# Matmuls of ones in TensorE's pauses ahead of the gate projection, the down projection and the experts

**Profile.** One profiled execution on the slowest core, in us unless ns is written; L12 is line 12 of the kernel. 1 busy time (PEld: TensorE's weight loads), 2 busy tenths in 40 slices (PEclk: granted clock), 3 DMA queues, 4 the chain that ended last, 5 costly groups with the idle time before them and its releaser, 6 DMA issues.

```text
span 937.8 us, 13659 instructions
## 1 busy us (share of the span) xinstructions
PE 755.1 (81%) x4346; PEld 484.5 (52%) x4346; DVE 681.3 (73%) x1303; ACT 473.6 (50%) x824; POOL 261.4 (28%) x241
## 2 busy tenths in 40 slices
PE   5687887589999999999986973697999988998270
PEld 2455655445555555555553442554555554777160
DVE  4999999669889889998847479547888864334224
ACT  0021111258888887887852474246888852222220
POOL 0624625623545720044001565010000000000304
PEclk9899988799999999999997985799999999999785
DMA  8200101631223241101020002547211100000323
GB/s 276 96 28 19 45 1 45 213 105 56 80 69 104 71 141 37 32 31 38 26 85 6 1 0 89 180 143 261 67 57 55 52 1 1 1 1 15 111 91 98
DMA packets 52690, 66.26 MB, mean 71 GB/s; under 512 B 4320, under 2 KB 44480, under 8 KB 52128
## 3 DMA queue, kind: packets, MB, share of 16 engines
q1 hardware_dynamic: 51584, 63.54, 20.4%
q0 software_dynamic: 768, 2.10, 0.7%
q10 hardware_dynamic: 288, 0.00, 0.0%
HBM read 42.56 MB, written 19.92 MB: 67 GB/s over the span
## 4 chain that ended last, share of the span: by engine, by line
PE 53%; DVE 25%; ACT 10%; issue 7%; POOL 2%; DMA 1%; ACTq 0%; SPq 0%; POOLq 0%; DVEq 0%
PE psum L574 36%; PE psum L778 14%; ACT R L1142 5%; DVE R L246 4%; DVE R L1398 4%; DVE R L254 4%; ACT R L1027 3%; DVE small L1554 2%; PE psum L800 2%; DVE R L1624 1%; DVE R L1609 1%; POOL R L1955 1%; DVE X L1372 1%; DVE stats L1365 1%; DVE X L1360 1%
## 5 line engine op out<-in xcount | busy, mean ns | idle before, releaser
L1142 ACT ACTIVATE R<-R,negm 128x1024 f32<-128x1024 f32 (+4 forms) x256 | 213.3, 852 | 27.9 <-DVE negm L1470 15.5
L778 PE MATMUL psum<-ident_s,R 128*128 128x128 f32 x1344 | 191.7, 275 | 24.8 <-ACT R L1027 13.8
L1027 ACT ACTIVATE R<-psum 128x512 f32<-128x512 f32 (+3 forms) x275 | 140.3, 515 | 110.5 <-PE psum L574 84.0
L778 PEld LDWEIGHTS psum<-ident_s,R 128*128 128x128 f32 x1344 | 154.8, 141 | 72.8 <-ACT R L1142 45.8
L1483 DVE COPY R<-psum 128x512 f32<-128x512 f32 (+1 forms) x192 | 122.8, 640 | 3.2 <-PE psum L778 2.9
L574 PE MATMUL psum<-qks 96*128 96x512 bf16 (+3 forms) x384 | 115.1, 356 | 3.4 <-DVE R L1650 1.8
L574 PE MATMUL psum<-R,vst 128*32 128x512 f32 x768 | 102.1, 604 | 0.0
L1881 POOL COPY vst<-R 128x128 f32<-128x128 f32 (+2 forms) x64 | 18.0, 283 | 294.5 <-PE psum L574 232.0
L1473 DVE CUSTOM_DVE_ANT_0 R<-psum,R 128x1024 f32<-128x1024 f32 x64 | 77.9, 1220 | 19.9 <-issue 11.6
L574 PE MATMUL psum<-R 128*128 128x128 f32 (+2 forms) x448 | 84.1, 343 | 1.0 <-ACT R L1027 0.9
L574 PEld LDWEIGHTS psum<-qks 96*128 96x128 bf16 x384 | 32.3, 98 | 81.6 <-DVE negm L1473 51.7
(11 more groups left out here) (270 smaller groups left out, 1193.7 us busy)
## 6 DMA issues: line engine op xcount, KB each, us to landing
qks<-q_parts SPq DMA_DIRECT2D x64, 96.0 KB
qks<-k_parts SPq DMA_DIRECT2D x32, 192.0 KB
R<-in_ctxT SPq DMA_DIRECT2D x2, 2048.0 KB, 8.4
R<-in_W SPq DMA_DIRECT2D x2, 2048.0 KB, 11.0
qks<-k_parts SPq DMA_DIRECT2D x32, 96.0 KB
q_parts<-R SPq DMA_DIRECT2D x7, 384.0 KB, 2.6
R<-in_attn_mask SPq DMA_DIRECT2D x1, 2048.0 KB, 8.5
R<-in_ctx SPq DMA_DIRECT2D x1, 2048.0 KB, 8.2
```

The lines of the kernel that those rows point to most:

```text
L778: m = pe.transpose(ps[bank][:, k * P:k * P + P], prob_of(p, j)[:, (k0 + k) * P:(k0 + k) * P + P], ident[:])
L1027: return act.activation(o, i, ACT.Copy)
L1142: act.activation(prob_of(p, j)[:, 0:w], tneg[j % 4][:, 0:w], ACT.Exp, bias=negm[:, j % 4:j % 4 + 1], scale=-1.0).then_inc(sg("exped"), 1)
```

**Old kernel.**

- median of 3 runs: 937.82 us (936.55 to 938.99)
- the profiled execution: 939.63 us, its span 937.8 us
- TensorE matmul (PE) busy: 755.1 us, 81%
- TensorE weight load (PEld) busy: 484.5 us, 52%
- VectorE (DVE) busy: 681.3 us, 73%
- ScalarE (ACT) busy: 473.6 us, 50%
- GpSimd (POOL) busy: 261.4 us, 28%
- mean granted TensorE clock: 0.932 of full speed
- chain that ended last: PE 53%, DVE 25%, ACT 10%, issue 7%, POOL 2%

**Computes.**

```python
def _L0_ffn_ref(x, w_gate, w_up, w_down):
    x = act_qdq(x)                       # scale = max|x| / 32767 over the whole tensor
    up = act_qdq(x @ lpbq_dequant(w_up).T)
    gate = act_qdq(x @ lpbq_dequant(w_gate).T)
    sig = fixed_qdq_u16(jax.nn.sigmoid(gate))
    gate = act_qdq(gate * sig)
    o = act_qdq(gate * up)
    return o @ lpbq_dequant(w_down).T

def _L1_ffn_ref(inputs, Wr, br, W1, b1, W2, b2):
    ...
    expert_in = jnp.einsum('nd,nec->ecd', x, dispatch)
    h = jax.nn.relu(jnp.einsum('ecd,edf->ecf', expert_in, W1) + b1[:, None, :])
    eo = jnp.einsum('ecf,efd->ecd', h, W2) + b2[:, None, :]
    out = jnp.einsum('ecd,nec->nd', eo, combine)
    return out.reshape(B, T, D)

x = _layernorm(x + _L0_attn_ref(x, ...))
x = _layernorm(x + _L0_xattn_ref(x, ctx_1024, ...))
x = _layernorm(x + _L0_ffn_ref(x, ...))
x = _layernorm(x + _L1_attn_ref(x, ...))
x = _layernorm(x + _L1_xattn_ref(ctx_1024, x, ...))
x = _layernorm(x + _L1_ffn_ref(x, ...))
```

**Change tried.** A helper `busy(n, bank)` issues `n` float32 matmuls of the constant `ones` (128x128) by itself into the first 128 columns of a PSUM bank that nobody reads at that time. It is called six times in TensorE's program, with 142 matmuls in all, and TensorE gets one more wait (all gate and up chunks copied out) ahead of the fourth call. The other engines' programs are the same.

```diff
@@ -574,6 +574,11 @@
                 return pe.matmul(o, l, r, start=a, stop=z, skip_group_check=True)
 
 
+            def busy(n, bank):
+
+                for _ in range(n):
+                    mm(ps[bank][:, 0:P], ones[:], ones[:], True, True)
+
             pe.wait_ge(loaded["stage_a"], 64)
             pe.wait_ge(sg("consts_on_chip"), 1)
 
@@ -838,7 +843,10 @@
             weights_transposed(0, ((0, FC, KC), (1, FC, KC)))
             pe.wait_ge(sg("pass"), 2)
             project_all(wo0, "1")
-            ln_transposes(1)
+            ln_transposes(1, 0, QT)
+            busy(6, 4)
+            ln_transposes(1, QT, NT)
+            busy(5, 4)
 
 
             def amax_spread(n):
@@ -857,6 +865,7 @@
                 m.then_inc(sg("gu_ready"), 1)
 
             amax_spread(0)
+            busy(9, 4)
             for n in range(4 * FC):
                 if n == 2 * FC + 2:
                     amax_spread(1)
@@ -874,7 +883,10 @@
                 m.then_inc(sg("xproj_ready"), 1)
             pe.wait_ge(sg("sn_squared"), 1)
             mm(ps[7][:, 16:28], ones[:], small[:, 28:40], True, True).then_inc(sg("sn_summed"), 1)
+            pe.wait_ge(sg("gu_copied"), 4 * FC)
+            busy(46, 2)
             amax_spread(4)
+            busy(10, 2)
             for i in range(NT):
                 pe.wait_ge(sg("hq_ready"), i + 1)
                 wait(pe, sg("added_ffn"), i - 1)
@@ -1003,6 +1015,7 @@
                     m.then_inc(sg("h_ready"), 1)
 
             pe.wait_ge(loaded["moe_w"], 32)
+            busy(66, 5)
             rows_turned(0)
             rows_turned(1)
             hidden(0)
```

**Outcome.** Run time went down by 0.6%.

The changed kernel takes 933.32 us (median of 6 runs, 929.22 to 934.58) against 938.20 us for the kernel before in the same comparison (median of 6, 935.99 to 939.58). The ratio is 0.994, 95% interval 0.9924 to 0.9956. The profiled execution took 934.58 us, its span is 932.6 us, and the mean granted clock rose from 0.932 to 0.952.

The account below looks back on a forecast made before the run. TensorE was taken to bound all three stretches. Gate, down projection and experts, with the short matmuls, summed to 6.7 us; with 1 us expected lost to overruns it wrote 5.3 us, predicting 932.5 us, range 929.8 to 936.5.

Parts of the forecast that it names:

- The gate: Gate matmuls from 509.9 us: 3.7 us slow, 1.9 us back, plus 0.4 us from the short matmul ahead.
- the short matmul ahead of it: Short matmul just ahead of the gate's matmuls: 0.4 us back if the clock is already up.
- The down projection: Down projection from 594.1 us: 4.8 us slow, 2.4 us back, plus 0.4 us from the spread at 590.53.
- The experts: Expert stage from 895.73 us: 3.6 us slow, about 1.6 us back, because part is a VectorE copy.
- The copy of VectorE in it: Part of the experts' slow 3.6 us is a VectorE copy, so only about 1.6 us comes back.
- The overruns: Fillers still running when real work is due: the 66 up to 3 us late; 1 us lost in all.
- The strongest case that the prediction made against itself: Fillers at half clock throughout: 46 and 66 overrun by about 11 and 20 us, kernel about 960 us; slower given 0.06.

**Why the prediction was right, and what its sum missed.**

The forecast was 932.5 us, 5.3 us less; the time is 933.32 us, 4.9 us less by the medians of one comparison. The cause stated was the one that the chip shows: three long runs of real matmuls used to begin at a granted clock of 0.50 (1.2 GHz) after a pause and now begin at 1.00 (2.4 GHz), because matmuls of ones fill the pause and the clock rises under them. With the ones cut short ahead of the down projection and the experts, so that they ended 6.6 and 9.6 us before the next matmul, and left out ahead of the gate, the clock had fallen again to 0.50, the down projection took 23.21 us instead of 20.99, and the kernel took 939.20 us against 939.72 us for the one without ones. "TensorE: Matmul & The Clock Gate" of the Trainium skill says in Part 1, on the HAM clock gate, that the throttled state is the default and that activity releases it; with that the traces agree (0.50 at 576:578 and 1.00 from 580:582 on, under ones that run without a pause).

**The gate: predicted 1.9 us and 0.4 us for the short matmul ahead of it, which spreads a maximum over the partitions (the spread); measured 1.83 and 0.31.** The gate's 66 records take 27.97 us instead of 29.80, and they do so too in a kernel that has only the 20 ones ahead of the gate.

**The down projection: predicted 2.4 us and 0.4 us for the spread; measured 2.37 and 0.31.** Its 96 records take 20.99 us instead of 23.36, and the same 20.99 us in a kernel that has only the 56 ones around its spread.

**The experts: predicted 1.6 us; measured 1.36.** The stage, from the first row transpose to the end of the last matmul, takes 16.61 us instead of 17.97. The copy of VectorE in it keeps its 0.5 us, as was said, but the first pair of row transposes doesn't halve either: 0.68 us to 0.46. Nothing of it was given back to the transfers that bring the rows.

The sum of these was forecast as 6.7 us and measures 6.2 us (1.83 + 0.31 + 2.37 + 0.31 + 1.36). The forecast then took off 1 us for overruns and wrote 5.3 us, where 6.7 - 1 is 5.7: its 932.5 us doesn't follow from its own terms, which give 932.1.

**The overruns (ones that are still running when the real work is due): predicted 1 us lost; measured none.** This step failed. The spread starts 0.85 us after the 46 ones and the rows 1.63 us after the 66. A matmul of ones was priced at 0.28 us at full clock from four real ones that took 1.11 us, and at twice that at half clock. In the changed kernel 13 of them took 5.81 us at half clock (0.45 us each), and the other 33 of the group took 13.18 - 5.81 = 7.37 us (0.22 us each). So 46 took 13.18 us where 15.0 were forecast, 66 took 16.45 us where 18.5 to 20.5 were, and 10 took 2.40 us where 2.8 were. "FP8 and Floating Point Precision" of the Trainium skill, section TensorE Precision Notes, gives true FP32 four passes through the array; an estimate by that, 4 x 128 columns at one column a cycle of the 2.4 GHz of full clock, is 0.213 us, and the trace agrees with its 0.22. At full clock one such matmul alone took 0.49 us, four took 1.16 and ten 2.40: 0.22 us for each and 0.2 to 0.3 us once for the group. So a figure from a short group prices long ones too high.

**A gain that was not forecast: 1.1 us between the end of the gate and the spread ahead of the down projection.** A spread in the middle of this stretch takes 0.47 us instead of 0.78 and starts at full clock, and two small operations of VectorE behind it, products of two columns, take 0.22 and 0.53 us instead of 0.85 and 0.68 (0.31 + 0.63 + 0.15 = 1.1). These 1.1 us are one instruction of GpSimd. GpSimd runs a row of instructions there that start 1.1 us apart, and in all eight kernels a product of VectorE that took 0.5 us or more ended 0.03 to 0.06 us behind the start of the next of them, while VectorE's operations with a single tensor input kept their 0.17 us between them. With the spread done 0.31 us earlier, the first product starts just ahead of such a start, and the second is done one GpSimd instruction sooner: 3.32 us after the row of GpSimd began, instead of 4.41. That GpSimd holds these products up is read from these times; no kernel without its instructions was run.

Why the clock is up at that spread is open. It rose at 566.3, 566.8 and 568.1 us, 1.2 to 2.1 us ahead of the spread, in the three kernels that have ones ahead of the gate, and in the five without them, 571.6 us in the kernel before, 2.8 us or more behind the spread's start. That the ones ahead of the gate bring it about is thus likely, but no ones stand near that spread. A kernel with ones placed close ahead of it did not hold the clock up there (its spread took 0.79 us).

**What was given back.** From the end of the down projection to the first row of the experts the changed kernel's trace takes 279.25 us (612.66 to 891.91) and that of the kernel before 278.27 us (617.46 to 895.73). All that the change has there is the 66 ones near its end, and 0.8 us of the 1.0 lie ahead of them (612.66 to 873.53 against 617.46 to 877.51). In six other kernels, with one or two of the three sites, shortened ones or ones elsewhere, this stretch took 278.3 to 280.8 us, whether ones were there or not, so the 1.0 us is put down to scatter; what makes it scatter was not looked into. The traces thus agree with the medians: 6.2 + 1.1 - 1.0 = 6.3 us from the layer norm ahead of the gate to the end, of which a start 1.1 us later, in the part of the kernel ahead of the change, leaves the 5.2 us by which the span is shorter.

That the forecast came within 1 us of the measured time is thus in part luck: the terms for the clock were 0.5 us too high, the sum was 0.4 us off, the 1 us of overruns did not occur, a gain of 1.1 us was not in it, and 2.1 us were taken back by scatter, 1.1 ahead of the change and 1.0 between the down projection and the experts (5.3 - 0.5 + 0.4 + 1 + 1.1 - 2.1 = 5.2).

**The strongest case that the prediction made against itself** was that the ones run at half clock throughout and overrun their pauses by 11 and 20 us, for which it gave 960 us; these two overruns on 937.8 us are 969. It did not come about: the clock was back at 1.00 some 5.6 us after the start of the 46 and 3.1 us after the start of the 66, and it did not fall at all under those ahead of the gate.

By medians alone the three sites can't be told from nothing: with one site each the kernel took 938.38, 937.93 and 937.76 us against 939.72 us, and each interval of the ratio holds 1. The three differences, 1.3, 1.8 and 2.0 us, add up to 5.1 us, next to the 4.9 us of the whole change. The ratios of the same kernels (0.9986, 0.9988, 0.9992) add up to 0.34%, or 3.2 us, so that nearness proves nothing; the prices of the sites come from the traces.

**What to carry to other kernels.**

Where a long run of matmuls on the critical path follows a pause, read the granted clock at its start: each microsecond at 0.50 that TensorE bounds is worth about half a microsecond, and here three such starts, with the spreads ahead of two of them, were worth 6.2 us of 938. Filling the pause paid where the filler ran until shortly before the real work (pauses of 0.4 to 1.6 us were left here); filler that ended 6.6 us early gave nothing, and lengths between these weren't tried. Filler that reaches into the real work would delay it; that did not occur here. Price the filler by many matmuls in a row, at both clocks, since it begins at the lower one.

**What the runs showed of the hardware.**

A start at half clock costs half of the time until the clock rises. In six kernels whose down projection begins at 0.50 the clock rose 4.2 to 4.8 us after its start, by the slice in which it changed, and the projection took 23.02 to 23.36 us: 2.03 to 2.37 us more than the 20.99 us at full clock. The kernel with the earliest rise has the lowest cost and the one with the latest the highest.

The clock can fall just before the filler begins. TensorE had done little between 570 and 574 us and again between 872 and 874 us of the changed kernel; in both places the clock was at 0.50 for most of the first microseconds of the ones (574 to 580 us, and 874 to 877 us), although it had been at 1.00 at 572 and at 872 and fell only near 573.1 and 873.5 (0.78 in 572:574 and 0.88 in 872:874). The time at half clock that the filler must cover is therefore to be counted from its own start, even where the clock was up a microsecond before it.

How long the clock stays up behind the work differs. In the kernel with shortened ones it was still at 1.00 at 590, 3.6 us after the last of 24 ones (586.40), and fell near 590.8, while in the kernel before it fell at about 878.8 (0.71 in 878:880), 1 us after a short group of matmuls that itself followed an idle time of 2 us.

The expert stage that begins at 0.50 doesn't always cost the same: 17.91, 17.92 and 17.97 us in three kernels, 18.95 and 18.98 us in two others. In the first three the clock rose 3.4 to 3.6 us after the start, in the last two 5.6 us after it, and the first group of 12 records, now at half clock in part, took 2.75 us instead of 1.76. The stage that begins at 1.00 took 16.60 or 16.61 us in all three kernels that have it.
